# Cross-attention queries computed already transposed, from uncentred x2

## What was changed

TensorE turns x2 itself, not the centred x2. The mean is subtracted within the query matmul: the column sums of Wq, made earlier by a matmul with ones, are multiplied with a diagonal matrix that holds each token's sum of x2. Wq's halves are the stationary side now, so the queries come out with head dimensions in the partitions and tokens in the columns. Their squares are summed over each head by a matmul with a block matrix of ones (64 KB more in the `small` input), into which epsilon times the variance has been added as ones times a diagonal matrix. Ln, Exp and the scaling work on 128x128 halves and write `qT` directly; the two turns and two copies behind the scaling are gone. Counts of several `keep_warm` calls change as shown. Allocations, semaphore names and renumbered waits are left out.

```diff
@@ -79,7 +79,8 @@
 KB_FIRST = 3 * P
 SM_Q, SM_G = 0, KD * D
-SM_COLS = SM_G + KD * NE
+SM_HEADS = SM_G + KD * NE
+SM_COLS = SM_HEADS + P
 def build(nc, kbd_in, pack, toe_in, w1, w3, w2, wkv_in, small_in, shared_in, pairs_in, out):
...
@@ -219,8 +224,8 @@
         ps = stack.enter_context(nc.psum_tensor("ps", [P, 8, BANK], F32))
         OUT_BANK, V0_BANK, V1_BANK = 4, 4, 5
         T_BANK, SUM_BANK, K_BANK, V_BANK = 5, 6, 7, 5
-        LN2_BANKS, LN3_BANKS = (7, 4), (6, 5)
-        Q_BANK, QT_BANKS = 2, (4, 5)
+        LN2_BANKS, LN3_BANKS = (7, 6), (6, 5)
+        Q_BANKS, QSS_BANKS, WSUM_BANK = (4, 5), (7, 6), 2
         OV_BANKS, PV_COLS = (1, 0, 3), slice(2 * P, 3 * P)
         def two(bank):
...
@@ -235,7 +240,13 @@
         conv_out = ps[:, OUT_BANK, 0:D]
         ffn_acc = ps[:, 4, 0:D]
-        q_at = ps[:, Q_BANK, 0:D]
+
+        def q_at(c):
+            return ps[:, Q_BANKS[c], 0:P]
+
+        def chunk(t, c):
+            return t[:, c * P:(c + 1) * P]
+
         gate_at = ps[:, 7, 0:NE]
         moe_acc = ps[:, 4, 0:D]
...
@@ -442,18 +452,15 @@
                                       v[:, r:PIECES_A:VS])
             last.then_inc(v_taken, 1)
             keys_from(0)
-            act.wait_ge(xcT_done, 2)
-            nc.scalar.copy(xr2[:, 0, :], ps[:, LN2_BANKS[0], 0:P]).then_inc(xr2_act, 1)
             keys_from(1)
-            act.wait_ge(q_done, 1)
-            nc.scalar.activation(qsq, q_at, ACT.Square).then_inc(qsq_done, 1)
-            act.wait_ge(qss_done, 1)
-            act.wait_ge(qeps_done, 1)
-            nc.scalar.activation(nrv[1], nss[1], ACT.Ln, scale=1.0 / AD, bias=qeps).then_inc(qln_done, 1)
-            act.wait_ge(qln_done, 1)
-            nc.scalar.activation(nry[1], nrv[1], ACT.Exp, scale=-0.5).then_inc(qrs_done, 1)
-            act.wait_ge(qTr_done, 2)
-            nc.scalar.copy(qT[:, 1, :], ps[:, QT_BANKS[1], 0:P]).then_inc(qT_act, 1)
+            for c in range(KD):
+                act.wait_ge(q_done, c + 1)
+                nc.scalar.activation(chunk(qsq, c), q_at(c), ACT.Square).then_inc(qsq_done, 1)
+            for c in range(KD):
+                act.wait_ge(qss_done, c + 1)
+                nc.scalar.activation(chunk(q_ln, c), ps[:, QSS_BANKS[c], 0:P], ACT.Ln, scale=1.0 / AD).then_inc(qln_done, 1)
+                act.wait_ge(qln_done, c + 1)
+                nc.scalar.activation(chunk(q_rs, c), chunk(q_ln, c), ACT.Exp, scale=-0.5).then_inc(qrs_done, 1)
             for p in range(PIECES_A):
                 act.wait_ge(score_done, p + 1)
                 if p >= PBUF:
...
@@ -626,26 +632,24 @@
                 apart = kz[:, 4 * KZ * c:4 * KZ * (c + 1)].rearrange("p (j x) -> p j x", j=4)[:, :, 0:P]
                 nc.vector.tensor_tensor(apart.rearrange("p j (r y) -> p j r y", r=4)[:, :, :, 0:AD],
                                         kraw.rearrange("p (h d) -> p h d", d=AD)[:, h].rearrange("p (r j) d -> p j r d", j=4),
-                                        head_scale(0)[:, h].rearrange("p (r j) d -> p j r d", j=4), ALU.mult).then_inc(kz_ready, 1)
+                                        head_scale[:, h].rearrange("p (r j) d -> p j r d", j=4), ALU.mult).then_inc(kz_ready, 1)
+            dve.wait_ge(wsum_done, 1)
+            nc.vector.tensor_scalar(wq_sum, ps[:, WSUM_BANK, 0:D], -float(HID), None, ALU.mult).then_inc(wsum_taken, 1)
             dve.wait_ge(down_done, 1)
             dve.wait_ge(fs_ready, 2)
-            link(nc.vector.scalar_tensor_tensor(x2, ffn_acc, fscale, x1, ALU.mult, ALU.add, accum_out=xsum[1]))
-            center(2, x2)
-            nc.vector.bn_stats(stats[2], x2).then_inc(stats_done, 1)
-            dve.wait_ge(xcT_done, 2)
-            nc.vector.tensor_copy(xr2[:, 1, :], ps[:, LN2_BANKS[1], 0:P]).then_inc(xr2_dve, 1)
-            aggregate(2)
-            link(variance(2))
-            nc.vector.tensor_scalar(qeps, var[2], RMS_EPS, None, ALU.mult).then_inc(qeps_done, 1)
-            dve.wait_ge(qsq_done, 1)
-            nc.vector.tensor_reduce(nss[1], qsq.rearrange("p (h d) -> p h d", d=AD), AX.X, ALU.add).then_inc(qss_done, 1)
-            dve.wait_ge(qrs_done, 1)
+            nc.vector.scalar_tensor_tensor(x2, ffn_acc, fscale, x1, ALU.mult, ALU.add, accum_out=xsum[1]).then_inc(x2_ready, 1)
+            dve.wait_ge(x2_ready, 1)
+            nc.vector.tensor_scalar(x2_sums, ident, xsum[1], None, ALU.mult).then_inc(x2_sums_set, 1)
+            link(nc.vector.bn_stats(stats[2], x2))
+            for k in range(KD):
+                dve.wait_ge(xcT_done, 2 + k)
+                nc.vector.tensor_copy(xr2[:, k, :], ps[:, LN2_BANKS[k], 0:P]).then_inc(xr2_taken, 1)
+            link(nc.vector.bn_aggr(mv[2], stats[2]))
+            link(nc.vector.tensor_scalar(var[2], mv[2][:, 1:2], LN_EPS, RMS_EPS * AD * HID * D, ALU.add, ALU.mult))
+            nc.vector.tensor_scalar(q_eps, ident, var[2], None, ALU.mult).then_inc(q_eps_set, 1)
             for c in range(KD):
-                h = slice(AH // 2 * c, AH // 2 * (c + 1))
-                nc.vector.tensor_tensor(qn.rearrange("p (h d) -> p h d", d=AD)[:, h], q_at.rearrange("p (h d) -> p h d", d=AD)[:, h],
-                                        head_scale(1)[:, h], ALU.mult).then_inc(qn_ready, 1)
-            dve.wait_ge(qTr_done, 1)
-            nc.vector.tensor_copy(qT[:, 0, :], ps[:, QT_BANKS[0], 0:P]).then_inc(qT_dve, 1)
+                dve.wait_ge(qrs_done, c + 1)
+                nc.vector.tensor_tensor(qT[:, c, :], q_at(c), chunk(q_rs, c), ALU.mult).then_inc(qT_done, 1)
             def turned(t):
...
@@ -830,7 +834,11 @@
                     b = half * i + j
                     last = nc.tensor.transpose(ps[:, 6 + i, j * P:(j + 1) * P], g[:, b * P:(b + 1) * P], ident)
                 last.then_inc(gT_done, 1)
-            keep_warm(0, 4)
+            pe.wait_ge(s_small, 16)
+            for k in range(KD):
+                last = nc.tensor.matmul(ps[:, WSUM_BANK, 0:D], ones, wq[:, k, :], start=k == 0, stop=k == KD - 1)
+            last.then_inc(wsum_done, 1)
+            keep_warm(0, 1)
             for b in range(HB):
                 if b % half == 0:
                     pe.wait_ge(gl_done, b // half + 1)
...
@@ -846,21 +854,28 @@
                     at = 4 * KZ * c + P * j
                     last = nc.tensor.transpose(ps[:, c, j * P:(j + 1) * P], kz[:, at:at + P], ident)
                 last.then_inc(kT_done, 1)
-            keep_warm(3, 2)
-            pe.wait_ge(xc_ready, 3)
+            keep_warm(3, 1)
+            pe.wait_ge(x2_ready, 1)
             for k in range(KD):
-                last = nc.tensor.transpose(ps[:, LN2_BANKS[k], 0:P], xc[2][:, k * P:(k + 1) * P], ident)
-            last.then_inc(xcT_done, 1)
-            pe.wait_ge(s_small, 16)
-            keep_warm(3, 2)
+                nc.tensor.transpose(ps[:, LN2_BANKS[k], 0:P], chunk(x2, k), ident).then_inc(xcT_done, 1)
+            pe.wait_ge(wsum_taken, 1)
+            pe.wait_ge(v_taken, 1)
+            pe.wait_ge(x2_sums_set, 1)
+            for c in range(KD):
+                nc.tensor.matmul(q_at(c), chunk(wq_sum, c), x2_sums, start=True, stop=False)
             for k in range(KD):
-                pe.wait_ge((xr2_act, xr2_dve)[k], 1)
-                last = nc.tensor.matmul(q_at, xr2[:, k, :], wq[:, k, :], start=k == 0, stop=k == KD - 1)
-            last.then_inc(q_done, 1)
-            keep_warm(6, 8)
+                pe.wait_ge(xr2_taken, k + 1)
+                for c in range(KD):
+                    last = nc.tensor.matmul(q_at(c), chunk(wq[:, k, :], c), xr2[:, k, :], start=False, stop=k == KD - 1)
+                    if k == KD - 1:
+                        last.then_inc(q_done, 1)
+            pe.wait_ge(q_eps_set, 1)
             for c in range(KD):
-                pe.wait_ge(qn_ready, c + 1)
-                nc.tensor.transpose(ps[:, QT_BANKS[c], 0:P], qn[:, c * P:(c + 1) * P], ident).then_inc(qTr_done, 1)
+                nc.tensor.matmul(ps[:, QSS_BANKS[c], 0:P], ones, q_eps, start=True, stop=False)
+            for c in range(KD):
+                pe.wait_ge(qsq_done, c + 1)
+                nc.tensor.matmul(ps[:, QSS_BANKS[c], 0:P], same_head, chunk(qsq, c), start=False, stop=True).then_inc(qss_done, 1)
+            keep_warm(3, 4)
             def scores(u):
...
@@ -877,8 +892,6 @@
             def values(p):
                 pe.wait_ge(exp_done, p + 1)
                 t = p // VS
-                if p == 0:
-                    pe.wait_ge(v_taken, 1)
                 for c in range(4):
                     last = nc.tensor.matmul(ps[32 * c:32 * (c + 1), OV_BANKS[t], PV_COLS], vz[:, 4 * p + c, :],
                                             pexp[p % PBUF][:, c // 2, c % 2, :], start=p % VS == 0,
...
@@ -894,9 +907,9 @@
                 nc.tensor.transpose(ps[:, OV_BANKS[t], 0:P], pvT[:, t * P:(t + 1) * P], ident).then_inc(ov_done, 1)
             pe.wait_ge(keys_taken, 2)
-            pe.wait_ge(qT_dve, 1)
+            pe.wait_ge(qT_done, 1)
             scores(0)
```

(39 more changed lines are left out.)

## The program it belongs to

```python
# per core: x [128 tokens, 256], ctx_2048 [128, 256]
x = x + tanh(g_xattn[0]) * conv_attention(ctx_2048, layernorm(x))      # stage 1
x = x + tanh(g_ffn[0])   * ternary_ffn(layernorm(x))                   # stage 2, gives x2
x = x + tanh(g_xattn[1]) * xattn(layernorm(x), ctx_2048)               # stage 3, gives x3
x = x + tanh(g_ffn[1])   * moe(layernorm(x))                           # stage 4

def xattn(x, context):                       # 32 heads of 8
    q, k, v = x @ Wq.T, context @ Wk.T, context @ Wv.T
    q, k = rmsnorm_of_each_head(q), rmsnorm_of_each_head(k)            # t * rsqrt(mean(t*t) + 1e-6)
    return softmax(q @ k.T * 8 ** -0.5) @ v
```

## The kernel as it stood

| | |
|---|---|
| median of 3 runs | 85.64 us |
| lowest, highest | 85.37, 93.24 us |
| the profiled execution | 85.15 us |
| span of its slowest core | 83.3 us (the cores: 80.8 to 83.3) |
| PE busy | 70.7 us, 85% of the span |
| DVE busy | 36.6 us, 44% |
| ACT busy | 34.0 us, 41% |
| chain that ended last, by engine | PE 61%, DVE 16%, DMA 9%, issue 5%, ACT 4%, POOL 2%, SPq 1% |

### One profiled run, no edit

How to read it: one execution, slowest core, us unless ns; L and a number is a source line. 1 busy time by engine, 2 the same in 40 slices (tenths; PEclk the granted TensorE clock), 3 DMA queues, 4 the chain that set the end, 5 groups by cost and what they waited for, 6 DMA issues and landing times.

```text
span 83.3 us, 1459 instructions; the slowest of 8 cores (80.8 to 83.3 us)
## 1 busy us (share of the span) xinstructions
PE 70.7 (85%) x563; PEld 57.3 (69%) x563; DVE 36.6 (44%) x101; ACT 34.0 (41%) x77; POOL 10.8 (13%) x28
## 2 busy tenths in 40 slices
PE   4909767958499949995899999999999999999970
PEld 4708566836499939974778966676868677779840
DVE  0220499599615996350039557522225042223020
ACT  6002076435640492536957134506155242634300
POOL 7020600535614500000000200000000000000000
PEclk9999999996557999999999999999999999999999
DMA  1969999999999999999995000000000000000001
GB/s 15 167 182 347 327 314 296 332 325 313 335 347 334 342 337 335 359 322 347 359 314 237 23 4 0 0 0 0 0 0 0 8 0 0 0 0 0 0 0 63
DMA packets 3318, 13.93 MB, mean 167 GB/s; under 512 B 496, under 2 KB 880, under 8 KB 2544
## 3 DMA queue, kind: packets, MB, share of 16 engines
q1 hardware_dynamic: 3312, 13.84, 51.7%
HBM read 13.71 MB, written 0.13 MB: 166 GB/s over the span
## 4 chain that ended last, share of the span: by engine, by line
PE 61%; DVE 16%; DMA 9%; issue 5%; ACT 4%; POOL 2%; SPq 1%
PE ps L940 24%; PE ps L966 12%; DMA lags<-in_lags 9%; DVE weighed_s L543 6%; PE ps L817 5%; PE ps L736 4%; PE ps L956 3%; ACT pexp L461 2%; PE ps L883 2%; DVE tern L563 2%; DVE below L561 2%; PE ps L839 2%; PE ps L871 2%; PE ps L858 1%; DVE wf L554 1%
## 5 line engine op out<-in xcount | busy, mean ns | idle before, releaser
L940 PE MATMUL ps<-wpair,xr 128*128 128x352 f32 x64 | 20.2, 461 | 0.0
L940 PEld LDWEIGHTS ps<-wpair,xr 128*128 128x128 f32 x64 | 11.6, 190 | 5.3
L736 PE MATMUL ps<-ones 128*128 128x128 f32 x74 | 12.1, 317 | 1.1 <-DVE ones L566 1.1
L736 PEld LDWEIGHTS ps<-ones 128*128 128x128 f32 x74 | 11.2, 229 | 1.1 <-DVE ones L566 1.1
L966 PE MATMUL ps<-wpair,gt 128*128 128x256 f32 x44 | 10.8, 379 | 0.0
L966 PEld LDWEIGHTS ps<-wpair,gt 128*128 128x128 f32 x44 | 8.2, 190 | 2.0
L693 DVE TENSOR_TENSOR pr<-ps,s 128x352 f32<-128x352 f32 x8 | 4.2, 525 | 10.2 <-PE ps L940 10.2
L485 ACT ACTIVATE sg<-pr,rs3sq 128x352 f32<-128x352 f32 x8 | 4.7, 589 | 8.1 <-DVE pr L693 8.1
L703 DVE TENSOR_TENSOR gg<-sg,prob 128x352 f32<-128x352 f32 x8 | 4.2, 525 | 7.0 <-ACT sg L485 6.9
L543 DVE TENSOR_TENSOR weighed_s<-ps,lags 128x1024 f32<-128x1024 f32 (+7 forms) x8 | 5.4, 749 | 4.0 <-POOL lags L368 4.0
L394 ACT ACTIVATE tern<-wf 128x682 fp32r<-128x682 f32 (+1 forms) x6 | 4.7, 795 | 3.4 <-DMA wf<-in_w 3.4
(11 more groups left out here) (143 smaller groups left out, 96.4 us busy)
## 6 DMA issues: line engine op xcount, KB each, us to landing
wpair<-in_pairs SPq DMA_DIRECT2D x6, 1088.0 KB, 24.6
wpair<-in_pairs SPq DMA_DIRECT2D x2, 960.0 KB, 19.2
wf<-in_w SPq DMA_DIRECT2D x4, 341.0 KB, 8.6
wf<-in_w SPq DMA_DIRECT2D x2, 384.0 KB, 11.7
ctxp<-in_wkv SPq DMA_DIRECT2D x1, 640.0 KB, 10.6
wshared<-in_shared SPq DMA_DIRECT2D x1, 608.0 KB, 31.7
lags<-in_lags SPq DMA_DIRECT2D x1, 576.0 KB, 7.2
kbd<-in_apart SPq DMA_DIRECT2D x1, 320.0 KB, 7.5
```

Of the source, the lines that this page charges most:

```text
L736: nc.tensor.matmul(ps[:, bank, 0:cols].rearrange("p (r n) -> p r n", n=P), ones, ones.unsqueeze(1).broadcast_to([P, cols // P, P]), start= ...
L940: last = nc.tensor.matmul(hbank(c, w)[:, 0:HE if c == SHARED else C2], a, b, start=n == 0, stop=n == len(terms[w]) - 1)
```

## A guess before measuring

The chain from x2 to the scores was taken to bound the kernel. Turns, copies, queries, squares, head sums, root and scaling summed to scores at about 36.3 us, 1.4 earlier; 1.3 taken from 85.5 gives 84.2 us, range 83.4 to 85.3.

## On the chip

New time over old: 0.9916, so faster.

| | before | after |
|---|---|---|
| median (runs) | 84.97 us (20) | 84.07 us (20) |
| lowest | 83.96 us | 83.57 us |
| ratio, 95% interval | | 0.9916 [0.989, 0.9941] |
| the profiled execution | 85.15 us | 84.43 us |
| span of its slowest core | 83.3 us | 82.6 us |

The account below looks back on a forecast made before the run.

Parts of the forecast that it names:

- The seam between stages 2 and 3: From x2 (32.6 us) to the first scores (37.75 us): nothing overlaps, so what this chain loses the kernel loses too.
- The early work: Ahead of x2: sums of Wq on TensorE, their copy on VectorE, falling where TensorE ran ones and VectorE idled 0.68 us.
- The scores start 1.4 us earlier, 1.3 taken: Start of the scores: at about 36.3 us, some 1.4 us earlier; 1.3 taken as every new handover may slip.
- the sum's term for the query matmuls: Query matmuls after the copies: queries end at 34.4 and 34.65 us, old matmul at 35.09; 0.22 to 0.24 us per float32 matmul.
- The mean terms fit in before the copies end: TensorE ahead of the query matmuls: the mean terms, 0.45 us, fit in before both copied halves are there.
- Statistics ahead of the copies bring both halves at 33.8 us: VectorE after x2: its statistics stand before its two copies, so both halves are there at about 33.8 us.
- TensorE might be granted a lower clock: Scores and values: lower clock and queueing new matmuls cancel the gain, ending about 87.5 us; chance 0.06 of over 2% slower.
- 84.2 us, from 85.5 us: Whole kernel: 1.3 us gained against 85.5 us gives 84.2 us, 1.5% faster; chance 0.72 of within 2%.

## Review

### Why the kernel gained, and why less than was forecast

The measured gain is 0.8% (ratio 0.9916, interval 0.989 to 0.9941). Its main cause is that the queries no longer have to be turned back. Before, after the first half's scaling came a turn on TensorE and a copy out of PSUM before the scores could start: 1.15 us from the scaling's start to the scores'. Now it is 0.43 us. With that turn and its copies alone taken out of the kernel before (the scores then read queries that were never turned), the stretch from the start of x2, the sum that ends stage 2, to the first exponential fell from 6.41 to 5.70 us. That is 0.71 of the 1.09 us by which the whole change shortened it (to 5.32 us), on every core.

The traces split the 1.09 us completely, from start to start, in us:

| step | before | after |
|---|---|---|
| x2 to the first copy of a turned half | 1.54 | 1.27 |
| to the first Square | 1.49 | 1.32 |
| to the first scaling | 1.48 | 1.55 |
| to the first scores | 1.15 | 0.43 |
| to the first exponential | 0.75 | 0.75 |

Of the 0.27 us in the first step, one matmul of ones fewer ahead of the first turn is worth 0.13 us when done alone, and leaving the centring out 0.10 us, measured by putting it back (the stretch then takes 5.42 us). The 0.17 us in the second step fit halves that move on singly; the step is 1.32 us with the centring put back too, so it is not the centring's, but no run isolates it. The third step got longer: the head sums by matmul, with Ln and Exp on 128x128 halves, are no faster than VectorE's reduction was. What they allow is a layout that needs no turn.

Point by point:

- *The seam between stages 2 and 3 is a chain of small dependent steps, and all behind it follows.* Right. Behind the first exponential every stretch is the same to 0.01 us: 8.80 us to the first expert matmul and 33.41 us from there to the last addition.
- *The early work (sums of Wq, their copy) falls into idle time.* Right, as far as it was measured. Added alone it left the stretches ahead of x2 as they were, with a ratio of 0.9976 [0.9933, 1.0019].
- *The scores start 1.4 us earlier, 1.3 taken.* Too much: it was 1.09. The step that failed is the sum's term for the query matmuls: their first half was to end 2.31 us after x2 starts, and the Square could start only after 2.59. The sum had counted the queue's spacing, 0.22 to 0.24 us for a float32 matmul, and left out that the last record's result comes later: a 128-column record is issued every 0.11 us but lasts 0.27. The six records up to the first half's end take 0.66 us of issue from 33.88, and the Square starts at 34.85, 0.31 us later. The end of the old matmul that the sum compared it with, 35.09 us, does hold this tail: four 256-column records from 33.95 on at 0.22 us each are issued by 34.83, and the old Square starts at 35.12. The Trainium skill, "TensorE: Matmul & The Clock Gate", sections "Single matmul latency" and "Back-to-back issue gap", keeps these two quantities apart; the trace agrees in kind, with 0.27 against 0.11 us for a record. The other 0.08 us lie between the Square and the scores, 1.98 us where 1.9 were forecast: from the first Ln to the scaling passed 0.66 us instead of 0.55, the head sums came 0.04 us later after the Square, and the last handover took 0.06 us less.
- *The mean terms fit in before the copies end.* Right: their four records are issued from 33.37 us on, 0.11 us each, so by 33.81, and the first copy ends at 33.82. Without all four diagonal matmuls the stretch from x2 to the first exponential was even 0.09 us longer, in one execution, and on all its cores.
- *Statistics ahead of the copies bring both halves at 33.8 us.* Right: 1.76 us after x2 starts, with 1.71 forecast.
- *TensorE might be granted a lower clock.* It did not happen: the granted clock was 1.00 on all cores from 30 to 80 us, before and after. The 87.5 us named for that case rest on no row, and no run tested them.
- *84.2 us, from 85.5 us.* The time came out at 84.07, but partly by two errors that cancel: the starting point of 85.5 us was read from three runs, and twenty gave 84.97, 0.53 us less, while the gain was put at 1.3 us where the medians differ by 0.90 (and the ratio gives 0.7).

The timed gain, 0.7 us, is also less than the 1.09 us of the trace. That difference was not traced to any work. In the executions of which the spans of all cores are known, the mean span of a core fell from 82.17 us (15 of before) to 81.09 us (18 of after), and the mean slowest core by 0.97 +- 0.11. The time is that of the slowest of eight, and which core that is, is decided ahead of x2: in one execution of the kernel before, x2 starts between 29.5 and 32.1 us. Scatter of this maximum is a reading that fits the medians (0.90 us) and the slowest core's 0.97; but 1.09 us lies outside the interval of the ratio (0.5 to 0.9 us), and the runs don't prove it.

### What to carry to other kernels

Where a result is turned only because the next matmul wants it the other way round, swap the operands of the matmul that makes it, and take the per-row operations behind it along: a sum over groups of columns becomes a matmul with a block of ones, a per-row offset or bias a diagonal product in the same accumulation. In a latency-bound chain count, for each matmul that somebody waits for, the issue of its records and the tail of the last one (0.31 us here from the end of the issue to the reader's start). And when a change in one stage is worth under 1%, judge it by that stage in the trace of every core, or by the mean span of the cores: the time of the slowest of eight scattered here by 0.4 us (standard deviation over executions), half of the gain.

### What the runs showed of the hardware

- With other matmuls in the queue, a weight load started 0.06 us after its input was ready; in the kernel that leaves out the four diagonal matmuls, the same load started after 0.12 us, from an idle TensorE. Idleness alone doesn't decide it: in the kernel before, the load for turning the queries back had stood idle for 0.27 us and started 0.04 us after the scaling ended (36.90 us):

```profile
36.94 0.34 PEld L863 LDWEIGHTS ps<-pk,qn 128*128 128x128 f32 x2 [0.27 <-DVE qn L645]
```

  A filler too many costs: with one matmul of ones fewer ahead of the first turn, the copy of the turned half started 0.13 us earlier.
- With the diagonal matmuls left out, five of eight cores took 0.6 to 2.0 us longer between the first exponential and the first expert matmul (9.38 to 10.75 us, the other three 8.79 or 8.80). TensorE stood still in the middle of the value matmuls, with no releaser that the profile shows, at a granted clock of 1.00. Its timeline on core 6:

```profile
38.66 1.06 PE L892 MATMUL ps<-pexp,vz 128*32 128x128 f32 x27
...
41.34 0.64 PE L892 MATMUL ps<-pexp,vz 128*32 128x128 f32 x13 [1.61 <-issue]
```

  A 0.02 MB packet of an instruction queue lands between 39 and 40 us on this core. On the five cores that stood still it lands 0.9 us or more after the core's first exponential, latest on the two that stood longest; on the other three, and on all sixteen cores of the traces of before and of the whole change, it lands 0.8 us after it at the latest. It looks like a late fetch of TensorE's instructions, but the order of these events was seen, not tested, and why the packet was late is open. No other kernel here shows such a stop.
- A granted clock of 1.00 in a row does not mean that matmuls run at their fast pace. In the kernel before, the 64 matmuls of the first stage's gather (L759) take 3.8 us from the first start to the last on core 7 and 1.9 us on core 0, with 1.00 granted on both from 12 to 20 us. Core 0, then core 7 (ns minimum/median/maximum, first and last start us):

```profile
L759 PE MATMUL ps<-weighed_s,vbd x64: 192/286/403, 13.5 to 15.4; 128*32 128x256 f32 x8, 128*32 128x224 f32 x8, 128*32 128x192 f32 x8, 128*32 128x160 f32 x8
```

```profile
L759 PE MATMUL ps<-weighed_s,vbd x64: 242/448/636, 14.8 to 18.6; 128*32 128x256 f32 x8, 128*32 128x224 f32 x8, 128*32 128x192 f32 x8, 128*32 128x160 f32 x8
```

  Core 3 of the same execution has the same pace as core 7, and its row says a granted clock of 0.50 from 15 to 19 us:

```profile
L759 PE MATMUL ps<-weighed_s,vbd x64: 242/448/636, 15.1 to 19.0; 128*32 128x256 f32 x8, 128*32 128x224 f32 x8, 128*32 128x192 f32 x8, 128*32 128x160 f32 x8
```

  Core 7 starts x2 at 31.6 us, core 3 at 31.3, core 0 at 29.5. After the change cores 0, 1, 2 and 6 show the slow pace (448 ns median), 1.00 granted too. So the pace is part of what spreads the cores ahead of x2, but not all: core 6, the last to start x2 (32.1 us), kept the fast pace here and was granted 0.50 from 20 to 25 us. The Trainium skill, "TensorE: Matmul & The Clock Gate", section "What's actually happening", has two states of 1.2 and 2.4 GHz of which the slower is the default. Core 3's row agrees with the slower one (0.50), and core 7's durations fit it, though its own row says 1.00.
